# The attention output u goes through DRAM into a transposed tile, and the maxima of the first two units move to other steps

**Profile.** One profiled execution on the slowest core, in us unless ns is written; L12 is line 12 of the kernel. 1 busy time (PEld: TensorE's weight loads), 2 busy tenths in 40 slices (PEclk: granted clock), 3 DMA queues, 4 the chain that ended last, 5 costly groups with the idle time before them and its releaser, 6 DMA issues. The chain is left out here.

```text
span 1021.1 us, 21589 instructions
## 1 busy us (share of the span) xinstructions
PE 908.9 (89%) x7072; PEld 632.4 (62%) x7072; DVE 682.0 (67%) x1412; ACT 563.6 (55%) x1208; POOL 353.5 (35%) x413
## 2 busy tenths in 40 slices
PE   1679899997899997899999989779999999999996
PEld 1645555554555554555555544458888888888885
DVE  7486977766978776968776875374655556565542
ACT  2315566665567765667756756635454444544453
POOL 5204324433324522334432432133333334334232
PEclk9757999998999998999999999979999999999999
DMA  1362442452343353253264330120101010110000
GB/s 72 90 159 64 107 94 62 97 127 79 92 113 73 68 143 91 63 125 84 48 144 95 94 85 2 58 114 22 40 25 62 0 62 21 41 62 0 22 21 22
DMA packets 37203, 72.48 MB, mean 71 GB/s; under 512 B 5488, under 2 KB 6896, under 8 KB 36848
## 3 DMA queue, kind: packets, MB, share of 16 engines
q1 hardware_dynamic: 37104, 71.21, 27.0%
HBM read 37.64 MB, written 29.36 MB: 66 GB/s over the span
## 5 line engine op out<-in xcount | busy, mean ns | idle before, releaser
L915 DVE TENSOR_REDUCE maxima<-ring 128x1 f32<-128x512 f32 (+3 forms) x640 | 368.2, 629 | 116.0 <-PE ring L441 68.5
L662 ACT ACTIVATE prob<-ring 128x512 f32<-128x512 f32 (+2 forms) x640 | 306.2, 565 | 137.4 <-PE ring L471 136.8
L796 POOL TENSOR_SCALAR_AFFINE_SELECT prob<-prob 128x512 f32<-128x512 f32 x128 | 81.6, 639 | 304.7 <-ACT prob L662 304.7
L431 PE MATMUL ring<-k_t,q_t 48*128 48x512 f32 (+3 forms) x768 | 147.3, 407 | 36.1 <-ACT prob L662 20.9
L471 PE MATMUL ring<-q_t,k_t 64*128 64x512 f32 (+3 forms) x768 | 152.0, 422 | 18.1 <-issue 10.6
L1433 POOL TENSOR_TENSOR h<-h 128x512 f32<-128x512 f32 x64 | 82.9, 1296 | 215.0 <-ACT h L1355 215.0
L489 PE MATMUL u_ps<-prob,v_one 128*32 128x512 f32 (+3 forms) x1536 | 148.8, 505 | 1.0 <-ACT u_sb L647 0.5
L1559 DVE TENSOR_TENSOR h_lo<-h,h_hi 128x512 fp32r<-128x512 f32 x64 | 54.4, 851 | 125.2 <-ACT h_hi L1362 125.2
L431 PEld LDWEIGHTS ring<-k_t,q_t 48*128 48x128 f32 x768 | 74.1, 196 | 86.3 <-ACT prob L662 54.5
L471 PEld LDWEIGHTS ring<-q_t,k_t 64*128 64x128 f32 x768 | 69.7, 191 | 77.1 <-issue 39.6
L1351 ACT ACTIVATE h<-h_ps,bias_in 128x512 f32<-128x512 f32 x64 | 44.0, 688 | 107.5 <-PE h_ps L1249 107.5
(11 more groups left out here) (178 smaller groups left out, 1719.1 us busy)
## 6 DMA issues: line engine op xcount, KB each, us to landing
spill_dram<-turned_hi SPq DMA_DIRECT2D x64, 256.0 KB, 3.5
q_t<-spill_dram SPq DMA_DIRECT2D x64, 192.0 KB, 3.9
k_t<-spill_dram SPq DMA_DIRECT2D x64, 192.0 KB, 4.5
spill_dram<-turned_lo SPq DMA_DIRECT2D x64, 128.0 KB, 3.3
y_dram<-y_sb SPq DMA_DIRECT2D x16, 256.0 KB, 2.0
a_in<-attn SPq DMA_DIRECT2D x7, 512.0 KB, 3.2
f_x_in<-x_dram SPq DMA_DIRECT2D x7, 512.0 KB, 4.0
x_work<-x_dram SPq DMA_DIRECT2D x3, 1024.0 KB, 4.9
```

Of the source, the lines that this page charges most:

```text
L431: last = nc.tensor.matmul(to[parity][:, i * w:(i + 1) * w], q_t[rows, g % 2, slab, qt * P:(qt + 1) * P], k_t[rows, g % 2, slab, k0:k0 + w] ...
L662: nc.scalar.activation(prob[:, e % P_RING, parity, s0:s1, 0:w], bank(where, "scores", 2 * pair + parity)[:, 0:(s1 - s0) * w].rearrange("p ...
L796: nc.gpsimd.affine_select(out=tile, in_=tile, compare_op=ALU.is_ge, fill=0.0, base=0, pattern=[[0, HG], [1, P]], channel_multiplier=-1).th ...
L915: nc.vector.tensor_reduce(maxima[qb][:, slot - KPB * qb, h0:h0 + 2 * many - 1:2], bank(where, "max", 2 * m + parity)[:, 0:many * w].rearra ...
```

**Starting point.**

| | before |
|---|---|
| time, median of 3 | 1027.29 us (1025.55 to 1027.68) |
| the profiled execution | 1022.83 us, span 1021.1 us |
| TensorE busy | 908.9 us, 89% |
| VectorE busy | 682.0 us, 67% |
| ScalarE busy | 563.6 us, 55% |
| GpSimd busy | 353.5 us, 35% |
| mean granted clock of TensorE | 0.955 |
| attention stage ends at | about 657 us of the span |

**Task.**

```python
# x: (4, 1024, 256), 16 heads of 16 columns, causal
q, k, v = layernorm(x) @ Wq.T, ... @ Wk.T, ... @ Wv.T      # q and k are layer-normed per head
scores = where(causal, q @ k.T, -1e30)
attn = softmax(scores) @ v                                  # per head, back to (4, 1024, 256)
x = x + attn @ Wo.T + bo
h = layernorm(x)
for e in range(8):                                          # gate: top 2 of 8
    inter = h @ wi.T + bi + (h @ lora_A[e].T) @ lora_B[e].T
    out += gate[e] * (relu(inter) @ wo.T + bo2)
return x + out
```

**Change tried.**

`u_sb` is written to DRAM for each unit and half. Two units (eight heads) together are read back as `v_in` (128 rows of values: head and column on the partitions, tokens along them) and `d_in` (the sums). VectorE inverts the sums on 128x16 elements, they go to DRAM and come back repeated over 16 partitions as `r_in`, and GpSimd multiplies into `attn_t`, which is already transposed. `u_round`, `out_turn`, `load_a` and `turn_a` are gone, and `normalise` on VectorE too. The last pair of units' second half is finished in the second stage. Of unit 0's 20 pairs of maxima 12 run before its first scores, the other 8 among its first 4 steps; then come 8 pairs of unit 1 in one piece, and the last 12 in steps 4 to 11. Batch 0 is written out, and the hardware loop has two batches in place of three. The cut diff:

```diff
+EARLY = 6
+GAP = 8
+FIRST_PAIRS_OF = [2, 2, 2, 2, 1, 1, 2, 2, 2, 2, 1, 1]
...
         def batches(eng, slots):
 
             slots(0, 0, 0, ROT, first=True)
-            with eng.Fori(0, B - 1) as b:
+            for g in range(GROUPS):
+                slots(0, g, ROT if g == 0 else 0, NSTEP)
+            slots(1, 0, 0, ROT)
+            with eng.Fori(1, B - 1) as b:
                 for g in range(GROUPS):
                     slots(b, g, ROT if g == 0 else 0, NSTEP)
                 slots(b + 1, 0, 0, ROT)
...
+            def u_away(b, g, qb):
...
+                sp.dma_start(u_dram[qb, g % 2], u_sb[:, qb, :]).then_inc(u_out[qb], 16)
...
+            def u_home(b, g, qb):
...
+                heads = u_dram[qb].rearrange("g (h d) c -> (g h) d c", d=2 * D)
+                sp.dma_start(d_in[:, qb, :], heads[:, D, :]).then_inc(u_back[qb], 16)
+                sp.dma_start(v_in[:, qb, :], heads[:, 0:D, :]).then_inc(u_back[qb], 16)
...
+                sp.dma_start(r_in[:, qb, :], r_dram[qb].rearrange("(h c) -> h c", h=2 * HG).unsqueeze(1).broadcast_to([2 * HG, D, BANK])
+                             ).then_inc(r_back[qb], 16)
...
-            def u_round(n, qb, where):
-
-                pe.wait_ge(u_stored, U_STORED_FREE + QB * n + qb + 1)
-                to = take(where, "u", qb, (attn_done, QB * n + qb + 1))
-                for i in range(KPB):
-                    last = turn(to[:, i * P:(i + 1) * P], u_sb[:, qb, i * P:(i + 1) * P])
-                last.then_inc(u_turned, 1)
...
+                    if opens(b, g) and e == ROT:
+                        for m in range(GAP // 2):
+                            max_pair(n + 1, g1, m, (where, 1))
+                        max_round(n, 1, where)
+                        for m in range(GAP // 2, GAP):
+                            max_pair(n + 1, g1, m, (where, 1))
...
-            for m in range(NMAX):
-
+            for m in range(NMAX0 + EARLY):
                 max_pair(0, 0, m, ("prologue", 0))
-                if m == NMAX0 + 2:
+                if m == NMAX0 + 1:
                     max_round(0, 0, ("prologue", 0))
...
+            def divide(b, g, qb):
+
+                pool.wait_ge(r_back[qb], 16 * (EC * b + g // 2 + 1))
+                to = attn_t[:, bass.ds(QB * b + qb, 1), g // 2, :]
+                nc.gpsimd.tensor_tensor(to.rearrange("p o c -> p (o c)"), v_in[:, qb, :], r_in[:, qb, :],
+                                        ALU.mult).then_inc(divided, 1)
...
+            def invert(b, g, qb):
+
+                dve.wait_ge(u_back[qb], 32 * (EC * b + g // 2 + 1))
+                nc.vector.reciprocal(d_in[:, QB + qb, :], d_in[:, qb, :]).then_inc(rden_done, 1)
...
+            sp.wait_ge(u_stored, 1 + QB * UNITS)
+            sp.dma_start(u_dram[1, 1], u_sb[:, 1, :]).then_inc(u_out[1], 16)
+            r_away(0)
             for name in shapes:
                 sp.dma_start(raw[name][:], dram[name]).then_inc(loaded[name], 16)
...
-            load_a(1)
+            sp.wait_ge(u_out[1], 16 * UNITS)
+            heads = u_dram[1].rearrange("g (h d) c -> (g h) d c", d=2 * D)
+            sp.dma_start(d_in[:, 1, :], heads[:, D, :]).then_inc(u_back[1], 16)
+            sp.dma_start(v_in[:, 1, :], heads[:, 0:D, :]).then_inc(u_back[1], 16)
             load_x(1)
+            r_home(0)
+            r_away(1)
+            r_home(1)
...
-            def turn_a(n):
-                pe.wait_ge(a_loaded, 16 * n)
-                for c in range(EC):
-                    pe.wait_ge(s_lo_done, 2 * n - 1 + c)
-                    for t in range(BT):
-                        last = nc.tensor.transpose(turn_ps[c][:, t * P:(t + 1) * P], a_in[:, t, c * P:(c + 1) * P], ident[:])
-                    last.then_inc(a_turned, 1)
...
+            for qb in range(QB):
+                pool.wait_ge(r_back[qb], 16 * PAIRS)
+                nc.gpsimd.tensor_tensor(attn_t[:, NB - QB + qb, EC - 1, :], v_in[:, qb, :], r_in[:, qb, :],
+                                        ALU.mult).then_inc(divided, 1)
...
             x2_lo(0, 0)
             weight_lo(dve, "w_in")
+            dve.wait_ge(u_back[1], 32 * PAIRS)
+            nc.vector.reciprocal(d_in[:, QB + 1, :], d_in[:, 1, :]).then_inc(rden_done, 1)
             dve.wait_ge(bias_loaded, 3 * 16)
```

More of the change, by code:

```diff
@@ L95, in max_pairs_of_step, with max_work @@
     return range(sum(MAX_PAIRS_OF[:e]), sum(MAX_PAIRS_OF[:e + 1]))
+EARLY = 6
+GAP = 8
+FIRST_PAIRS_OF = [2, 2, 2, 2, 1, 1, 2, 2, 2, 2, 1, 1]
+assert sum(FIRST_PAIRS_OF[:4]) == NMAX - NMAX0 - EARLY and sum(FIRST_PAIRS_OF[4:]) == NMAX - GAP
+def max_work(b, g, e):
+    if not (isinstance(b, int) and b == 0 and g == 0):
+        return [(1, m) for m in max_pairs_of_step(e)]
+    at = sum(FIRST_PAIRS_OF[:e])
+    if e < ROT:
+        return [(0, NMAX0 + EARLY + at + i) for i in range(FIRST_PAIRS_OF[e])]
+    at += GAP - sum(FIRST_PAIRS_OF[:ROT])
+    return [(1, at + i) for i in range(FIRST_PAIRS_OF[e])]
 QKV_ROUNDS = TT // 2
@@ L104, with attention @@
 QKV_AT = {6: 0, 8: 1, 10: 2}
+TURN_AT = 4
+MAXR_AT = 5
 USES = dict(scores=(0.12, "act", 0.48, 0), max=(0.18, "dve", 0.60, 0), qkv=(1.4, "act", 0.5, 0),
-            turn=(0.45, "act", 0.6, 0), u=(0.45, "dve", 0.5, 0), x=(0.45, "dve", 0.6, 0.5),
-            max_t=(0.1, "act", 0.2, 0), out_turn=(0.45, "dve", 0.6, 0.5), out_project=(1.3, "dve", 0.6, 0))
+            turn=(0.45, "act", 0.6, 0), x=(0.45, "dve", 0.6, 0.5),
+            max_t=(0.1, "act", 0.2, 0), out_project=(1.3, "dve", 0.6, 0))
 PV_US = 1.0
 C_COLS = HG * 2 * KPB
-def attention(nc, sems, spill, x, w_qkv, affine_in, w_attn, b_attn, w_xa, attn, ident, x_in, w_out_hi, w_out_lo, w_xa_hi, w_xa_lo, bias_out):
+def attention(nc, sems, spill, x, w_qkv, affine_in, w_attn, b_attn, w_xa, attn_t, away, ident, x_in, w_out_hi, w_out_lo, w_xa_hi, w_xa_lo, bias_out):
     ctx = ExitStack()
@@ L223, in ends, with back, opens, follows @@
             return isinstance(b, int) and b * GROUPS + g == UNITS - 1 - back
+        def back(b, g):
+            return (b, g - 1) if g else (b - 1, GROUPS - 1)
+        def opens(b, g):
+            return not follows(b, g)
+        def follows(b, g):
+            return not (isinstance(b, int) and b == 0 and g == 0)
+        def completes(b, g):
+            return g % 2 == 0 and follows(b, g)
         def section(b, g):
@@ L315, in slots @@
                 for e in range(lo, hi):
-                    if e == ROT and g == 0 and not isinstance(b, int):
+                    if e == ROT and g == 0 and not (isinstance(b, int) and b == B - 1):
                         sp.wait_ge(x_turned, X_ROUNDS * (b + 1))
@@ L333, in slots @@
                         fetch_rows(n + 1, (g + 1) % GROUPS, 1)
-                    if e == 0:
+                    if e == (ROT if opens(b, g) else 0):
                         store_maxima(n, g, 1)
+                    if e == 1 and follows(b, g):
+                        u_away(*back(b, g), 1)
+                    if e == 2 and completes(b, g):
+                        r_away(*back(b, g), 0)
+                    if e == 3 and completes(b, g):
+                        u_home(*back(b, g), 1)
+                    if e == 4 and completes(b, g):
+                        r_home(*back(b, g), 0)
+                    if e == 8 and completes(b, g):
+                        r_away(*back(b, g), 1)
+                    if e == 2 and g % 2 and follows(b, g - 1):
+                        r_home(*back(b, g - 1), 1)
                     if e == 6 and n1:
                         store_maxima(n + 1, (g + 1) % GROUPS, 0)
+                    if e == 6:
+                        u_away(b, g, 0)
+                    if e == 8 and g % 2:
+                        u_home(b, g, 0)
                     if e == 6 and n2:
@@ L530, in slots @@
                 for e in range(lo, hi):
-                    maxes = list(max_pairs_of_step(e)) if n1 else []
+                    maxes = max_work(b, g, e) if n1 else []
                     pairs = len(step_pairs(e))
+                    if opens(b, g) and e == ROT:
[4 more added lines that the diff above has]
+                            max_pair(n + 1, g1, m, (where, 1))
                     score_pair(n, g, e, 0, where)
-                    for m in maxes[0:1] if pairs == 2 else maxes:
-                        max_pair(n + 1, g1, m, where)
+                    for ahead, m in maxes[0:1] if pairs == 2 else maxes:
+                        max_pair(n + ahead, (g + ahead) % GROUPS, m, (where, ahead))
                     if pairs == 2:
                         score_pair(n, g, e, 1, where)
-                        for m in maxes[1:]:
-                            max_pair(n + 1, g1, m, where)
+                        for ahead, m in maxes[1:]:
+                            max_pair(n + ahead, (g + ahead) % GROUPS, m, (where, ahead))
                     if e % PV_EVERY == PV_EVERY - 1:
@@ L545, in slots @@
                                 pv_step(n - 1, (g - 1) % GROUPS, NSTEP + e - back)
-                    if e == 0:
```

(80 more changed lines are left out.)

86 lines of the change are left out of this document (47 added, 39 removed).

**Predicted.** TensorE, busy 89% of the span, was taken to set the pace in attention units and second-stage blocks. Terms 16 + 7 + 1 + 3 + 5 + 2 - 5 = 29 us gained, from 1027.3 to 998 us, 8 times in 10 between 986 and 1011.

**Outcome.** Change in run time: +1.2%.

The changed kernel takes 1038.29 us (median of 13, 1029.29 to 1044.61) against 1026.21 us before (median of 13, 1022.32 to 1031.43). The ratio is 1.0119, with a 95% interval of 1.0086 to 1.0151: 12 us slower.

The account below looks back on a forecast made before the run.

Parts of the forecast that it names:

- the term for the order of the first maxima: Start of attention: 8 pairs of VectorE's first maxima, about 9 us, leave and largely come back between steps 3 and 4; 2 us gained.
- the strongest way to a slower time: Attention units: SyncE's longer queue blocks, q_t and k_t rows come 2.5 us late in 16 units; 40 us lost, slower 0.05.
- 7 us gained from the removed transposes of the second stage: Second stage's blocks: the transposes of a_in keep TensorE busy 8.1 us, of which 7 us come back.
- 16 of 21 us from the transposes of u: Attention units: these transposes keep TensorE busy 21.0 us; 16 us come back, as TensorE also waits for others between steps.
- nearly in full: Attention units and second stage's blocks: TensorE sets the pace, so work leaving its queue shortens the time by nearly as much.
- 3 us from banks that the division held: TensorE's waits for banks that the division on VectorE held go away; about 3 us gained.
- 5 us from one back edge less: Hardware loop: two back edges leave TensorE standing 10.6 us; one goes with the written-out batch, about 5 us gained.
- 5 us lost at the second stage's start: VectorE waits for sums whose transfer is issued behind the weights, and the routing has little slack to st_lo; 5 us lost.

**Why the prediction was wrong.**

The prediction was 998 us, 29 us faster, and the kernel became 12 us slower. What leaves TensorE was counted nearly rightly (its busy time fell by 26.9 us; the rows of the removed transposes hold 30.4). The step that failed is the rest of the sum: two costs were left out of it, and the term for the order of the first maxima had the wrong sign. These three are the main cause of the outcome, and undoing any one of them brings the changed kernel back to within 0.4% of the time before:

- **The sums and values of u in SyncE's queue: 13.2 us.** With u's trips through DRAM left out of the attention stage alone, the changed kernel fell from 1.0119 to 0.9990 of the time before, and its attention stage from 556.85 to 547.8 us in the traces. The prediction named this as the strongest way to a slower time, at 40 us, with a chance of 5% for slower as a whole, and left it out of the sum. The mechanism was right and the size was smaller: k_t's rows are late by up to 5.8 us, 11.6 us in all in the trace, and the issuing engine stands 21.5 us for ScalarE's copy of u and 10.3 us for u's landing ahead of them. That it is the waits, and not the added traffic of the trips, is argued from landing times that didn't change (4.5 us in the median); no run parted the two.
- **`at_lo`, the difference of two tiles on VectorE, beside GpSimd: 12.8 us.** The prediction took 7 us gained from the removed transposes of the second stage, TensorE being busy nearly all the time there. It didn't look at what the transpose did besides: it left its result in PSUM. Without it VectorE reads two tiles in SBUF, and beside the same additions of GpSimd 1257 ns stand in the median where 690 stood, on the path to the next projection, for which TensorE waits 8.0 us in all, before not at all. With ScalarE's rounding moved ahead of two Relu, so that `at_lo` meets no addition of GpSimd, the changed kernel took 1025.09 us in place of 1038.29, and a block went from 43.65 to 42.03 us. Against the 42.96 of before that is 0.93 us a block, 5.6 us in six blocks: the term of 7 us was about right as far as this shows, and its price was missing.
- **The order of the first maxima: 2 us gained predicted, 8.7 us lost.** The step was that the pairs which leave the start "come back largely as the piece of 8 pairs". They came back whole (18 reductions in 9.25 us), as a piece in which ScalarE has 0.69 us of work in 12. And the chain from the maxima to the rows of q_t, hidden behind steps 0 to 3 before, stands open twice: TensorE waits 2.5 us ahead of the first scores, ScalarE 7.0 and 4.7 us ahead of step 4. The first copy of u comes at 99.98 us in place of 94.66. With the old order put back alone it comes at 94.73, and the changed kernel took 1029.03 us in place of 1038.29.

The other terms:

- **16 of 21 us from the transposes of u.** With 96 of the 128 taken out of the kernel before, TensorE's busy time fell by 8.3 us, since what is left of each group no longer overlaps, and the kernel became 8 us faster (4 to 12). For all 128 that makes 11 to 16 us, an estimate. The premise that what leaves TensorE's queue shortens the time "nearly in full" held in that run.
- **3 us from banks that the division held.** Those waits (3.7 us) went, and the waits for VectorE's maxima grew from 8.1 to 20.6 us. Nothing of it is seen as gain. With the old turns of the banks counted again the kernel took 1036.76 us and the waits were 18.7 us, so the order of the banks isn't why they grew; what is stays open.
- **5 us from one back edge less.** With batch 0 written out alone in the kernel before it took 1025.79 us, ratio 0.9983 with an interval (0.9946 to 1.0020) that holds both 1 and this gain. In the trace the boundary gained 5.0 us, and the loop's exit gave 4.8 back; in the changed kernel the one back edge left costs 7.5 us, where two cost 10.6. The gain isn't shown, and isn't excluded.
- **5 us lost at the second stage's start.** VectorE waited 4.15 us as foreseen, but `st_lo` came only 1.1 us later, since two small instructions of the routing, 2.03 and 2.02 us long before beside GpSimd, took 0.19 and 0.95. The mechanism was right and the size off.

The terms found one by one don't add up exactly. By the median times 13.2 + 12.8 + 8.7 are 34.7 us lost; against them stand 11 to 16 us for the transposes of u, 5.6 for those of the second stage and 1.7 for the loop, which leaves 11 to 16 us where 12 were measured. By place in the traces the three are smaller: 9.0 us in the attention stage, 10.3 behind it and 5.3 in the start, 24.6 together, where the whole trace is 6.1 us longer. Each difference from the changed kernel is uncertain by 4 to 5 us, and the three weren't undone together. Open is also why the changed kernel's median lies 9 us above its profiled execution, and those of the three kernels with one cause undone only 1.4 to 4.1 us. The mean clock alone doesn't tell it: with `at_lo` out of GpSimd's way two executions at a mean clock of 0.940 took 1027.4 and 1027.7 us, where those of the changed kernel at 0.940 and 0.941 took 1038.2 to 1041.7.

**What to carry to other kernels.**

An instruction that is removed for its own time may have had another service: here a transpose kept one input of a VectorE difference in PSUM, and beside GpSimd that difference took 1.29 us for two tiles, without it 4.05. For each reader of the new source, ask what stands beside it, and look at that time for what it may grow to. A transfer whose issue waits for an engine holds up what the same engine is to issue behind it, so ask which loads stand there. Putting the new waits behind the loads that feed the next unit would be the thing to try; no run here did. When a part of a group of overlapping instructions is taken out to price it, read what left the engine from the trace: of four transposes three were gone, and only half of their busy time. And a lump of work that is moved out of a start in which one engine sets the pace gains nothing if it becomes a lump again, with an open chain before and behind.

**What the runs showed of the hardware.**

- One VectorE subtraction of 128x512 fp32 with a result in fp32r takes 690 ns in the median (692 at most) from PSUM and SBUF, also beside GpSimd's additions. From two tiles in SBUF it takes at least 676 to 684 ns, but up to 2884 ns beside them. Instructions of VectorE on 128x32 and 128x4 elements took 2.03 and 2.02 us beside GpSimd, and 0.19 us and 0.95 us in another place.
- Four transposes of 128x128 in a row kept TensorE busy 0.66 us, a lone one 0.33 us.
- A back edge of the hardware loop left TensorE standing 5.2 to 5.4 us in the kernel before and 5.3 to 7.5 us in kernels with two batches in the loop. The Trainium skill, "Runtime: NRT & Kernel Launch", section "Instruction fetch mechanics", says that a taken branch whose target isn't in the window forces a fetch before execution goes on. The standing fits that, as the trace puts it to nothing that it records; no run here shows the fetch itself.
- The mean granted clock of the same program differs between executions: 0.932 to 0.953 in the changed kernel, with 1044.6 to 1029.2 us.
